# An attention and feed-forward kernel: filling products of 256 columns in the tail, and a new order of the work on every engine

**Profile.** One profiled execution on the slowest core, in us unless ns is written; L12 is line 12 of the kernel. 1 busy time (PEld: TensorE's weight loads), 2 busy tenths in 40 slices (PEclk: granted clock), 3 DMA queues, 4 the chain that ended last, 5 costly groups with the idle time before them and its releaser, 6 DMA issues.

```text
span 94.5 us, 1735 instructions; the slowest of 8 cores (94.3 to 94.5 us)
## 1 busy us (share of the span) xinstructions
PE 90.9 (96%) x559; PEld 59.6 (63%) x563; DVE 75.1 (79%) x221; ACT 57.3 (61%) x122; POOL 53.0 (56%) x72
## 2 busy tenths in 40 slices
PE   4976999999999999999999999999899999999998
PEld 1322574466854878877678777758897355665562
DVE  1099999989999689996965988789979889935940
ACT  5514399588746965955467785463769965476300
POOL 6899838426000898899675736789788100059100
DMA  0699996000000049993000000000000000000023
GB/s 21 189 170 276 204 327 260 0 0 7 3 0 0 0 121 358 297 243 104 0 0 0 0 7 0 0 0 0 0 0 3 0 7 0 0 0 0 0 111 111
DMA packets 2810, 6.66 MB, mean 71 GB/s; under 512 B 498, under 2 KB 1138, under 8 KB 2418
## 3 DMA queue, kind: packets, MB, share of 16 engines
q1 hardware_dynamic: 2802, 6.56, 24.6%
HBM read 6.04 MB, written 0.52 MB: 69 GB/s over the span
## 4 chain that ended last, share of the span: by engine, by line
PE 89%; POOL 4%; DVE 3%; ACT 1%; issue 1%; POOLq 0%
PE G L1129 15%; PE U L1159 14%; PE U L1266 14%; PE A L1074 8%; PE B L1112 4%; PE B L1115 4%; PE B L1113 4%; PE B L1116 4%; PE G L1141 3%; PE G L1266 3%; PE A L1254 2%; PE A L1238 2%; PE A L1159 2%; PE B L1254 2%; PE B L1238 2%; PE X L1173 1%
## 5 line engine op out<-in xcount | busy, mean ns | idle before, releaser
L1129 PE MATMUL G<-Ek,cT 128*65 128x512 f32 x32 | 16.3, 592 | 0.0
L1159 PEld LDWEIGHTS U<-Mblk,Eq 128*128 128x128 f32 x112 | 14.2, 190 | 2.6 <-issue 1.7
L1159 PE MATMUL U<-Mblk,Eq 128*128 128x130 f32 x112 | 15.2, 278 | 0.3 <-ACT Eq L486 0.3
L1266 PE MATMUL U<-warm 128*128 128x512 bf16 x59 | 15.2, 379 | 0.1
L486 ACT ACTIVATE Ek<-B 128x512 f32<-128x512 f32 x16 | 9.2, 592 | 6.9 <-PE B L1113 6.7
L750 DVE TENSOR_REDUCE nmk<-A 128x1 bf16<-128x512 f32 x16 | 10.8, 678 | 0.7 <-PE A L1074 0.5
L752 DVE TENSOR_REDUCE nmq<-A 128x8 bf16<-128x512 f32 x16 | 10.7, 681 | 0.3 <-PE A L1074 0.2
L486 ACT ACTIVATE Eq<-B 128x512 f32<-128x512 f32 x16 | 9.0, 590 | 3.0 <-PE B L1116 2.7
L1266 PEld LDWEIGHTS U<-warm 128*128 128x128 bf16 x63 | 6.0, 98 | 6.6 <-issue 1.7
L784 DVE TENSOR_TENSOR V<-U,rs 128x512 f32<-128x512 f32 x14 | 9.6, 686 | 0.3
L1074 PE MATMUL A<-cS,wkS 128*128 128x512 f32 x16 | 8.4, 545 | 1.4 <-DVE nmk L750 0.7
(11 more groups left out here) (175 smaller groups left out, 200.3 us busy)
## 6 DMA issues: line engine op xcount, KB each, us to landing
fw_raw<-w SPq DMA_DIRECT2D x1, 1024.0 KB, 7.1
c_rows<-w SPq DMA_DIRECT2D x1, 1024.0 KB, 5.5
ffn_rows<-rowsB SPq DMA_DIRECT2D x1, 1024.0 KB, 9.7
c_rows<-c SPq DMA_DIRECT2D x4, 128.0 KB, 5.4
x_rows<-x SPq DMA_DIRECT2D x4, 128.0 KB, 5.3
xr<-xg SPq DMA_DIRECT2D x2, 256.0 KB, 6.0
cT<-ctxT SPq DMA_DIRECT2D x1, 390.0 KB, 6.2
wk_raw<-wk SPq DMA_DIRECT2D x1, 256.0 KB, 3.0
```

Of the source, the lines that this page charges most:

```text
L1129: last = pe.matmul(G[0:KK, :], cT[:, b, j, :], Ek[b % 2][:, j, :], start=j == 0, stop=j == NJ - 1)
L1159: last = pe.matmul(bank[:, q * UW:q * UW + MW], Eq[b][:, q, j * P:(j + 1) * P], Mblk[b % 2][:, q, :], start=True, stop=True)
L1266: pe.matmul(bank[:, 0:512], warm[:, 0:P], warm[:, :], start=True, stop=True)
```

**Old kernel.**

| what | value |
|---|---|
| median of three runs | 96.21 us (96.14 to 96.47) |
| the profiled execution: its time | 96.2 us |
| its span on the slowest core | 94.5 us |
| TensorE matmul busy | 90.9 us (96%) |
| VectorE busy | 75.1 us (79%) |
| ScalarE busy | 57.3 us (61%) |
| GpSimd busy | 53.0 us (56%) |
| granted TensorE clock, all windows | 1.00 |

**Reference program.**

```python
x = x + attention(layernorm(x), ctx, ctx, Wq, Wk, Wv, Wo, bo, g)   # linear attention, 8 heads of 64
x = x + ffn(layernorm(x), gamma, beta, w1, b1, w3, b3)
# attention: q softmax over d, k softmax over n, context = k v^T, out = context^T q, Wo, norm over channels
# ffn: layernorm, int8 fake-quantised linear w1, gelu, int8 fake-quantised linear w3
# fake quantisation: s = max|row| / 127, round(row / s) * s, for rows of the activations and of the weights
```

**Change tried.** The filling products of the tail stream 256 columns of the constant instead of 512. The bias product and the product of group 1 are called half by half, and the counts of fillers between the calls of the tail are new. The order of calls is also new in the lists of GpSimd, VectorE, ScalarE and TensorE, from the head to the tail. One filler of the first eleven is gone, and one is added between the guard products of the head.

```diff
-WARM_MATMULS = 11
+WARM_MATMULS = 10
...
 # GpSimd, head
-            memset("ones_c0", cA[0][C:KK, :].bitcast(F32), 1.0)
-            memset("ident", ident[:, :], 0.0)
+            memset("nmq0", nmq[:, :, :, :], 0.0)
             memset("M0", Mblk[0][:, :, :], 0.0)
             memset("nmk0", nmk[:, :, :, :], 0.0)
-            memset("nmq0", nmq[:, :, :, :], 0.0)
+            memset("M0b", Mblk[0][C:P, :, P + 1:MW], 1.0)
+            memset("M0a", Mblk[0][0:C, :, P:P + 1], 1.0)
+            memset("ident", ident[:, :], 0.0)
             affine("ident1", ident, ALU.not_equal, 1.0, 0, [-1, P], 1)
...
 # ScalarE, head
             prep_c(0)
-            c_again(0)
             wk_hi()
             wq_hi()
-            c_again(1)
+            c_again(0)
             k_row(0)
...
 # VectorE, head
+            c_lo0()
             identity_copy("identb", identb)
-            c_lo0()
-            wk_lo0()
             input_stats(0)
             maximum(0, 0)
+            input_moments(0)
             maximum(0, 1)
-            input_moments(0)
+            rsqrt("p0", "w")
             maximum(0, 2)
+            rsqrt("p0", "seed")
             maximum(0, 3)
-            rsqrt("p0", "w", "seed", "s", "q1", "q2", "r", "y")
+            wk_lo0()
+            rsqrt("p0", "s", "q1", "q2", "r", "y")
             input_shift("p0")
...
 # VectorE, tail
-            ffn(1, "s2", "inv2", "round2_0", "round2_1")
+            ffn(1, "s2", "inv2", "round2_0", "round2_1", "tr_1")
             ffn(0, "f")
-            ffn(1, "tr_1", "f_0", "f_1")
+            ffn(1, "f_0", "f_1")
...
-                bank = G if stage == "start" else U
+                bank, width = (G, N) if stage == "start" else (U, N if stage == "head" else N // 2)
                 for _ in range(n):
-                    pe.matmul(bank[:, 0:512], warm[:, 0:P], warm[:, :], start=True, stop=True)
+                    pe.matmul(bank[:, 0:width], warm[:, 0:P], warm[:, 0:width], start=True, stop=True)
...
 # TensorE, tail
-            keep_warm("tail", 3)
+            keep_warm("tail", 6)
             ffn_transpose(0, 0, 0)
-            keep_warm("tail", 3)
-            ffn_bias(0, 0)
-            keep_warm("tail", 3)
-            ffn_matmul(0, 0)
-            keep_warm("tail", 6)
+            keep_warm("tail", 1)
+            ffn_bias(0, 0, 0)
+            keep_warm("tail", 4)
+            ffn_matmul(0, 0, 0)
+            keep_warm("tail", 4)
             residual_transpose(1)
             keep_warm("tail", 10)
             weight_scales(1)
-            keep_warm("tail", 9)
+            keep_warm("tail", 10)
+            ffn_transpose(0, 1, 0)
             weight_inverses(1)
-            keep_warm("tail", 1)
-            ffn_transpose(0, 1, 0)
             keep_warm("tail", 6)
             ffn_transpose(1, 0, 0)
             ffn_transpose(1, 0, 1)
-            ffn_bias(1, 0)
+            ffn_bias(1, 0, 0)
+            ffn_bias(1, 0, 1)
+            ffn_matmul(1, 0, 0)
+            ffn_matmul(1, 0, 1)
+            keep_warm("tail", 2)
+            ffn_bias(0, 1, 0)
+            keep_warm("tail", 3)
+            ffn_matmul(0, 1, 0)
             keep_warm("tail", 1)
-            ffn_matmul(1, 0)
-            ffn_bias(0, 1)
-            keep_warm("tail", 3)
-            ffn_matmul(0, 1)
-            keep_warm("tail", 2)
             ffn_transpose(1, 1, 0)
             ffn_transpose(1, 1, 1)
-            ffn_bias(1, 1)
-            keep_warm("tail", 1)
-            ffn_matmul(1, 1)
-            keep_warm("tail", 12)
+            ffn_bias(1, 1, 0)
+            ffn_bias(1, 1, 1)
+            ffn_matmul(1, 1, 0)
+            ffn_matmul(1, 1, 1)
+            keep_warm("tail", 13)
```

More of the change, by code:

```diff
@@ L53 @@
 CONST_V = [
-    "warm", "magic", "neg_magic", "identb", "wk_lo0", "q_sel", "g8", "ident16",
+    "warm", "magic", "neg_magic", "identb", "wk_lo0", "q_sel", "ident16", "g8",
 ]
@@ L360, in residual_scaled @@
                 pool.tensor_tensor(x1b[g][:, :], x1b[g][:, :], rsw[1], ALU.mult).then_inc(pool_done, 1)
-            memset("ones_c0", cA[0][C:KK, :].bitcast(F32), 1.0)
-            memset("ident", ident[:, :], 0.0)
+            memset("nmq0", nmq[:, :, :, :], 0.0)
             memset("M0", Mblk[0][:, :, :], 0.0)
             memset("nmk0", nmk[:, :, :, :], 0.0)
-            memset("nmq0", nmq[:, :, :, :], 0.0)
+            memset("M0b", Mblk[0][C:P, :, P + 1:MW], 1.0)
+            memset("M0a", Mblk[0][0:C, :, P:P + 1], 1.0)
+            memset("ident", ident[:, :], 0.0)
             affine("ident1", ident, ALU.not_equal, 1.0, 0, [-1, P], 1)
+            memset("A1", Aext[C:KK, :, C:C + 1], 1.0)
+            memset("A2", Aext[C:KK, 1:H, 0:C], 0.0)
             memset("ones_c3", cA[3][C:KK, :].bitcast(F32), 1.0)
+            memset("M1", Mblk[1][:, :, :], 0.0)
+            memset("M1a", Mblk[1][0:C, :, P:P + 1], 1.0)
             memset("hsel", hsel[:, :], 1.0)
-            memset("ones_c2", cA[2][C:KK, :].bitcast(F32), 1.0)
-            memset("M1", Mblk[1][:, :, :], 0.0)
+            memset("ones_c0", cA[0][C:KK, :].bitcast(F32), 1.0)
             wk_lo1()
             memset("ones_c1", cA[1][C:KK, :].bitcast(F32), 1.0)
-            wq_lo()
+            memset("M1b", Mblk[1][C:P, :, P + 1:MW], 1.0)
+            memset("A0", Aext[0:C, :, C:C + 1], 0.0)
             affine("hsel1", hsel, ALU.is_ge, 0.0, C * GUARD, [1, HID], -C)
[L376 to L379, removed]
+            memset("ones_c2", cA[2][C:KK, :].bitcast(F32), 1.0)
             affine("hsel2", hsel, ALU.is_ge, 0.0, C - 1 - C * GUARD, [-1, HID], C)
             c_lo(1)
-            memset("M0b", Mblk[0][C:P, :, P + 1:MW], 1.0)
-            memset("A2", Aext[C:KK, 1:H, 0:C], 0.0)
+            wq_lo()
             c_lo(2)
             q_n(1)
-            memset("M1b", Mblk[1][C:P, :, P + 1:MW], 1.0)
             q_lo(1)
+            c_lo(3)
             q_n(2)
-            c_lo(3)
             q_lo(2)
@@ L392, in _ @@
             weight_rows(0, 0)
+            weight_rows(0, 1)
             halve(0, 0, 2)
             halve(0, 0, 3)
-            weight_rows(0, 1)
-            q_n(3)
+            halve(0, 1, 1)
+            halve(0, 1, 2)
             weight_rows(0, 2)
             weight_rows(0, 3)
-            halve(0, 1, 1)
-            halve(0, 1, 2)
             halve(0, 1, 3)
+            q_n(3)
             q_lo(3)
@@ L410, in _ @@
             weight_rows(1, 0)
+            halve(2, 0, 1)
             weight_rows(1, 1)
-            halve(2, 0, 1)
             residual_bias(0)
             weight_rows(1, 2)
+            weight_rows(1, 3)
             halve(2, 0, 2)
-            weight_rows(1, 3)
             halve(2, 0, 3)
@@ L562, in _ @@
             exp(0, 0)
+            prep_c(1)
+            a_copy(1)
             exp(0, 1)
-            prep_c(1)
+            q_again(0)
+            c_again(1)
+            exp(0, 2)
             prep_c(2)
             a_copy(0)
-            exp(0, 2)
-            prep_c(3)
-            q_again(0)
             exp(0, 3)
-            a_copy(1)
             q_rows(0)
@@ L576, in _ @@
             exp(0, 5)
+            k_row(1)
             exp(0, 6)
-            k_row(1)
             exp(0, 7)
             exp(1, 0)
+            c_again(3)
+            q_again(1)
             exp(1, 1)
-            c_again(2)
[L583 to L589, removed]
+            exp(1, 2)
+            prep_c(3)
+            exp(1, 3)
+            prep_q(2)
+            q_rows(1)
+            kv_copy(1)
+            c_again(2)
+            q_again(3)
+            scales_copy(0)
             exp(1, 4)
-            scales_copy(0)
-            kv_copy(1)
             exp(1, 5)
+            exp(1, 6)
             k_row(2)
-            exp(1, 6)
             exp(1, 7)
-            prep_q(3)
-            q_again(3)
             exp(2, 0)
             exp(2, 1)
+            q_again(2)
             q_rows(2)
@@ L604, in _ @@
             exp(2, 3)
+            prep_q(3)
             weight_copy(0, 0)
             kv_copy(2)
+            exp(2, 4)
             inverses_copy(0)
-            exp(2, 4)
             exp(2, 5)
@@ L625, in _ @@
             weight_copy(0, 1)
+            gelu_table()
             weight_copy(1, 0)
-            diagonal(0, 0)
             first_round(0)
             square(2)
+            diagonal(0, 0)
             transposed(0, 0, 0)
+            square_last()
             transposed(0, 0, 1)
-            square_last()
             weight_copy(1, 1)
-            gelu_table()
             first_gelu()
             variance(1)
+            first_round(1)
+            diagonal(0, 1)
             scales_copy(1)
-            first_round(1)
+            transposed(0, 1, 0)
+            inverses_copy(1)
             diagonal(1, 0)
-            inverses_copy(1)
             transposed(1, 0, 0)
-            transposed(0, 1, 0)
-            diagonal(0, 1)
-            transposed(0, 1, 1)
             gelu_half(0)
             gelu_half(1)
+            transposed(0, 1, 1)
             diagonal(1, 1)
```

(221 more changed lines are left out.)

**Outcome.** The kernel now needs 6.0% more time.

The changed kernel takes 102.17 us (median of 6 runs, 101.34 to 102.65) against 96.23 us before. The ratio is 1.060, with a 95% interval from 1.055 to 1.066: slower by 6%. The forecast was 94.6 us.

The account below looks back on a forecast made before the run. TensorE was taken as busy almost without a break from 8 us, so its chain's start and the tail set the time. 96.2 - 0.7 - 1.2 - 0.1 = 94.2, with 0.4 for new waits 94.6 us, range 93.4 to 96.3.

Parts of the forecast that it names:

- the reordered middle: TensorE's full middle part: same work in another order, counted as zero, with 0.4 us left for new waits.
- The head: Before TensorE's chain starts: first maximum about 1.2 us earlier, part given back by operations now ahead; 0.7 us gained.
- The tail: Behind the last attention product: 1.2 us less VectorE waiting for TensorE, perhaps 0.1 from the conversion moved before group 0's output.
- VectorE's wait for the transposed residual: In the tail: a 0.3 us wait for TensorE on the path, counted in the 1.2 us saved.
- the first wait for group 1's transposes: In the tail: 1.0 us wait for group 1's transposes, of which six fillers hold perhaps 0.5.
- The waits for group 1's products: In the tail: 2.6 us for two products, of which one filler ahead of each is about 0.4 us.
- The rival: In the tail: TensorE pauses, clock halves, group 1's some 4 us double where on the path; about 97.5 us, slower 0.15.
- Halving the bias call: Bias instruction halved in the program: alone changes nothing, as the halves keep their order.

**Why the prediction was wrong.**

**The step that failed: the reordered middle, taken as the same work in another order and counted as zero, with 0.4 us left for new waits.** I read the reordered lists for the head and the tail only. One call in the middle was moved ahead of its data. The row maximum of the second weight matrix had started at 40.85 us before, behind enough other work that the matrix had landed. In the new list VectorE reached it at 37.1 us on the slowest core and waited 3.86 us for the transfer, and the attention products of the next sequence waited behind it. That is the main cause of the measured outcome: putting this one call back took the changed kernel from 102.17 to 96.44 us, and moving it forward alone in the kernel before took that from 96.22 to 101.44 us. The rows to ask for were the time of that maximum, the issue of the matrix's transfer (33.15 us) and its landing time (5.5 us on the profiled core, up to 7.1 on others): the sum, 38.7 to 40.3 us, shows that a maximum reached at about 37 us must wait. This step accounts for 5.7 of the 7.6 us by which the forecast of 94.6 us missed. Even with the call put back, the 96.44 us lie above the range forecast (93.4 to 96.3): as told below, the head gained less than counted and the tail nothing, and in four of those ten runs one core's clock fell.

**Why a wait of 1.6 to 3.9 us became 6 us.** Two things add up. First, the wait is not the same on each core: all eight load 1 MB at about the same time, and it took 4.8 us on core 3 and 7.1 us on core 2. In the profiled execution the six cores that kept their clock ended 56.7 to 56.8 us after that maximum began: at 95.0 us where it began at 38.29, at 96.1 where it began at 39.30, at 97.3 where it began at 40.58. So a delay of the maximum reached the end of the core one for one, and the slowest core sets the time. Second, the clock fell on two cores; they ended 58.4 and 58.6 us after the maximum (98.5 and 99.6 us), 1.7 and 1.9 us later than the others' distance gives. It was not simply the longest wait that brought the clock down: waits of 3.29 and 3.86 us did, 3.33 and 3.58 did not. On the slowest core TensorE's pause ahead of the next attention product was 3.3 us, and the windows behind it, with a granted clock of 0.84 and 0.59 over 3 us each, hold 3.4 us at 1.2 GHz, half of it lost: 3.3 and 1.7 make the 5.0 us by which the last sequence's attention started later there.

That is the 5.1 us of the profiled execution, the fastest of the six (101.34 against 96.2 us). In four of the other five the slowest core shows a mean clock of 0.966, twice as far below 1.000, and ends at 100.2 to 100.9 us. No trace of these is kept, so whether their second loss lies behind the wait too or in the tail is not shown.

The Trainium skill, "TensorE: Matmul & The Clock Gate", section "HAM oscillation — how this bites in real kernels", describes this course: a wait for a transfer leaves TensorE idle, and the work behind the wait starts at the lower clock. The trace agrees on core 1, where the clock fell at about 42.3 us, as the work resumed behind a pause of 2.75 us. On the slowest core the work started at the full clock, which fell 0.9 us later; and on cores 4 and 6, with pauses of 2.79 and 3.04 us, it did not fall at all.

**The head, forecast to gain 0.7 us: reached on two cores of eight, and less on the slowest.** The first maximum came 0.5 to 1.2 us earlier, and the first logits 0.4 to 0.8 us earlier on seven cores (for example 10.68 us against 11.44), but only 0.23 us earlier on the slowest core (11.19 against 11.42). There the first guard product waited for the conversion of the key weights, which the transfer released at 5.45 us. I had counted the copies ahead of the first maximum and not the transfer behind them, which becomes the next bound.

**The tail, forecast to gain 1.3 us: the second step that failed, as a new collision took the gain back.** The terms that were counted came out near their size. VectorE's wait for the transposed residual went from 0.3 us to nothing the list of waits shows, and the first wait for group 1's transposes from 1.01 to 0.48. The waits for group 1's products went from 2.6 to 1.6, but mostly because group 0's output, done elsewhere before, now fills one of them: from the conversion of the transposes to the output of a product VectorE took 1.61 and 1.58 us before and 1.43 and 1.41 after, some 0.35 gained. What was not counted is GpSimd. ScalarE's copy of the inverse weight scales now comes earlier relative to VectorE's chain, its copy releases GpSimd's product of the scaled residual, and that product runs while VectorE rounds group 1: 1.69 us for the two halves instead of 0.62, on the path, on every core. With the copy placed later in the kernel that has the maximum put back, this rounding took 0.62 us again, but the second one ran into GpSimd's last step and took 1.34 us; the time went from 96.44 to 95.90 us, of which only about 0.2 us remain against runs without a fallen clock. What the tail would take with no collision at all was not run. An estimate from that run's core 2, 24.08 us less the 0.7 of the second collision against 24.37 before, is 1.0 us gained.

The Trainium skill, "SBUF — State Buffer", section "Who interferes with whom", says that GpSimd and VectorE share a pair of ports, and that an operation like this rounding, one tensor in SBUF by a scalar, can need it whole and then waits until GpSimd's operation is done, if that was issued first. The trace agrees: the first half took 0.35 us as before, the second 1.42, and it ended at 89.5 us, right behind GpSimd's product at 89.4.

**The rival, a falling clock behind the narrow fillers: true in kind, not the main cause.** With the narrow fillers alone in the kernel before, the time was 96.75 us, 1.002 of before (0.998 to 1.005): cores at the full clock ended 0.5 to 0.8 us earlier, and in seven of ten runs one or two cores fell to 1.2 GHz for about 3 us of the tail (3.4 on the profiled one) and ended some 1.4 us behind them. I priced it at about 2.9 us over the forecast, taking all of group 1's work at half speed; only its first bias and part of its first product were. In the profiled execution of the changed kernel the granted clock is 1.00 throughout the tail of the slowest core, and the clock's part lies in the middle, behind the wait for the matrix; for its other executions this is not shown.

**Halving the bias call, forecast to change nothing,** was not run by itself; the order of the halves is the same, and the bias products of group 1, four in each of two places, took 1.08 and 1.10 us before and 1.10 both times after.

**What to carry to other kernels.**

When lists are reordered, look in each moved call for waits on transfers, and compare the time at which the list reaches it with the issue plus the longest landing time of any core and of more than one execution, not that of the core on the page. In a list worked off in order, a wait for data that only one call needs is a wait for every call behind it. Narrower fillers save nothing where TensorE has to wait anyway; they gain where the wide ones ran on past the release of the next product, and cost where the pause they leave brings the clock down on one core of eight. And before an engine off the path is started earlier, see which instruction of the busy engine it will then run beside.

**What the runs showed of the hardware.**

- Pauses of nearly the same length did not decide alone whether TensorE's clock fell. With narrow fillers in the tail, in one execution of one program, core 2 lost it behind pauses of 1.28, 1.34 and 0.40 us, and core 0 kept it with 1.22, 1.35 and 0.40. Behind the wait for the matrix, core 1 lost it with 2.75 us, and cores 4 and 6 kept it with 2.79 and 3.04.
- VectorE's rounding of 128 x 512 floats in place, in two halves that take 0.62 us together, took 1.69 us beside a product of GpSimd over 128 x 512; VectorE's conversion out of PSUM did not lengthen beside GpSimd's work (0.29 us with and without).
- One megabyte loaded by each of eight cores at the same point of the program landed after 4.8 to 7.1 us in one execution, and the core does not fix it: core 2 took 5.5 us in the kernel before, 7.1 in the changed one, and from 4.8 to 8.0 over the profiled executions of all six kernels.
